# Giving step 8 of a Mamba chunk's products with C to GpSimd: eight and eight in strict turn, in place of nine on VectorE and seven on GpSimd

## What was changed

Step 8 leaves `BY_VECTOR` and thereby joins `BY_GPSIMD`. The odd steps stay with VectorE, and all even steps are GpSimd's. The semaphore counts follow from the lengths of the two lists, and TensorE makes eight spreads of C in a chunk in place of nine.

```diff
-BY_VECTOR = sorted([s for s in range(STEPS) if s % 2 == 1] + [8])
+BY_VECTOR = [s for s in range(STEPS) if s % 2 == 1]
 BY_GPSIMD = [s for s in range(STEPS) if s not in BY_VECTOR]
```

## The computation

```python
deltaA = jnp.exp(jnp.einsum('bld,dn->bldn', delta, A))
deltaBu = jnp.einsum('bld,bln,bld->bldn', delta, Bm, u)
def step(state, inp):
    dA, dBu, c_t = inp
    state = dA * state + dBu
    y = jnp.einsum('bdn,bn->bd', state, c_t)
    return (state, y)
_, ys = lax.scan(step, init, (deltaA, deltaBu, Cm))   # along the positions
y = ys + u * D
y = y * silu(res)
```

## The kernel as it stood

| | |
|---|---|
| median of 3 runs | 6715.78 us (6714.75 to 6724.28) |
| profiled execution | 6717.97 us, span 6716.2 us |
| busy in the whole span | PE 83%, DVE 75%, POOL 65%, ACT 48% |
| busy from 101 to 3980 us (3879 us, the Mamba chunks) | DVE 3350.16, POOL 3290.19, PE 3221.24, ACT 2605.33 us |
| granted TensorE clock there | 0.80 of full speed |
| POOL's waits from 100 to 3980 us | 470.1 us for a carry, 112.2 us for a sum in `psy` |
| DVE's waits there | 282.2 us for `da`, 93.9 us for delta's PSUM, 24.3 us for `c_spread` |

### One profiled run, no edit

How to read it: one execution, slowest core, us unless ns; L and a number is a source line. 1 busy time by engine, 2 the same in 40 slices (tenths; PEclk the granted TensorE clock), 3 DMA queues, 4 the chain that set the end, 5 groups by cost and what they waited for, 6 DMA issues and landing times. The chain is left out here.

```text
span 6716.2 us, 62421 instructions
## 1 busy us (share of the span) xinstructions
PE 5543.9 (83%) x16500; PEld 2243.0 (33%) x16500; DVE 5067.6 (75%) x5317; ACT 3213.0 (48%) x5160; POOL 4359.6 (65%) x1714
## 2 busy tenths in 40 slices
PE   6788888887888888888888859998789778649997
PEld 2222222222222222222222214444657434314443
DVE  4888888888888888888888869998676444414566
ACT  5666666666666666766666632222001122113222
POOL 4888888888888888888888860000578777763000
PEclk8787887887877878878778769999789888879998
DMA  3434344444344444443444434110210122121798
GB/s 90 101 92 111 89 108 98 98 105 101 92 105 95 104 102 95 107 99 93 102 98 104 98 113 161 50 56 32 54 43 21 35 48 50 39 42 45 267 359 300
DMA packets 302630, 672.14 MB, mean 100 GB/s; under 512 B 123490, under 2 KB 138338, under 8 KB 295810
## 3 DMA queue, kind: packets, MB, share of 16 engines
q1 hardware_dynamic: 249218, 563.45, 32.4%
q10 hardware_dynamic: 19584, 73.41, 2.7%
q0 software_dynamic: 33536, 32.32, 2.3%
HBM read 252.85 MB, written 147.65 MB: 60 GB/s over the span
## 5 line engine op out<-in xcount | busy, mean ns | idle before, releaser
L857 DVE TENSOR_TENSOR_SCAN hb<-da,carry,hb 128x512 f32<-128x512 f32 x2048 | 2476.1, 1266 | 320.7 <-ACT da L1108 292.2
L769 POOL TENSOR_TENSOR hb<-delta_du_by_state,b_by_state 128x2048 f32<-128x2048 f32 x512 | 2309.6, 4532 | 188.7 <-PE psy L983 112.2
L1108 ACT ACTIVATE da<-delta_du_by_state,a_by_state 128x512 f32<-128x512 f32 x2048 | 1376.6, 684 | 620.3 <-DVE hb L857 601.0
L774 POOL TENSOR_TENSOR hb<-hb,c_by_state 128x2048 f32<-128x2048 f32 x224 | 1011.3, 4515 | 471.0 <-ACT carry L1122 471.0
L983 PE MATMUL psy<-hb,fold 128*32 128x512 f32 x4096 | 703.1, 766 | 624.8 <-DVE hb L840 546.9
L1207 PE MATMUL e_up<-e_xn,w 128*128 128x512 f32 x2048 | 1008.8, 619 | 97.7 <-DMA e_xn<-x_normed 95.8
L1225 ACT ACTIVATE e_hid<-e_up,b 128x512 f32<-128x512 f32 x512 | 350.8, 687 | 1530.4 <-PE e_up L1207 1530.3
L1216 PE MATMUL e_down<-e_hid,w 128*128 128x512 f32 x2048 | 965.7, 596 | 22.9 <-ACT e_hid L1225 22.9
L840 DVE TENSOR_TENSOR hb<-hb,c_spread 128x2048 f32<-128x2048 f32 x288 | 652.4, 2265 | 24.8 <-PE c_spread L965 24.3
L1341 POOL DMA_INDIRECT src_rows<-node_src,s_idx x512 | 550.9, 1076 | 156.0 <-issue 156.0
L1207 PEld LDWEIGHTS e_up<-e_xn,w 128*128 128x128 f32 x2048 | 401.0, 200 | 566.8 <-issue 529.7
(11 more groups left out here) (319 smaller groups left out, 6232.7 us busy)
## 6 DMA issues: line engine op xcount, KB each, us to landing
delta_du_by_state<-delta_du SPq DMA_DIRECT2D x2048, 128.0 KB, 2.4
early_expert_outputs<-e_y ACTq DMA_DIRECT2D x128, 512.0 KB, 2.9
y_in<-early_expert_outputs SPq DMA_DIRECT2D x32, 2048.0 KB, 25.2
b_by_state<-b_c_rows SPq DMA_DIRECT2D x128, 256.0 KB, 5.0
y_gates<-gates SPq DMA_DIRECT2D x32, 1024.0 KB, 20.9
x_in<-in_x SPq DMA_DIRECT2D x32, 512.0 KB, 3.6
c_by_state<-b_c_rows SPq DMA_DIRECT2D x128, 128.0 KB, 5.5
x<-in_x SPq DMA_DIRECT2D x32, 512.0 KB, 3.6
```

Of the source, the lines that this page charges most:

```text
L769: g.tensor_tensor(hb[s % 4][:, :, :], rep[d % 2][:, :, 1, :], bt[par][:, gr:gr + 1, :].to_broadcast([P, QB, T]), ALU.mult).then_inc(dbu_ma ...
L774: g.tensor_tensor(hb[s % 4][:, :, :], hb[s % 4][:, :, :], ct[par][:, gr // 2:gr // 2 + 1, :].to_broadcast([P, QB, T]), ALU.mult).then_inc( ...
L857: v.tensor_tensor_scan(hb[s % 4][:, q, :], da[DA_OF[e]][:, :], hb[s % 4][:, q, :], carry[:, QB * d + q, gr:gr + 1], ALU.mult, ALU.add).the ...
L1108: f(da[DA_OF[e]][:, :], rep[d % 2][:, q, 0, :], ACT.Exp, scale=a_rep[:, QB * d + q, gr:gr + 1]).then_inc(da_made, 1)
```

## Forecast, written ahead of the run

It took the Mamba chunks to be bound through VectorE's scans and products and the small ScalarE and TensorE pieces between; up to 4.2 us a chunk, 2.4 kept, over 31 chunks gave 75 us: 6640 us, between 6590 and 6700.

## Timing with the edit

Run time went down by 0.75%.

The changed kernel takes 6667.86 us (median of 4 runs, 6663.73 to 6671.34) against 6717.3 us before (4 runs, 6714.75 to 6724.28): 49.4 us less, a ratio of 0.9925 with a 95% interval of 0.9907 to 0.9942. The forecast was 6640 us, between 6590 and 6700.

What follows compares the result with a forecast made beforehand.

Steps and rivals of the forecast that it cites:

- GpSimd's product fits into a hole: Mamba chunk, GpSimd at step 8: its 4.515 us product fits the 5.11 us wait for step 8's sum, averaging 3.6 us.
- the 2.27 us of its product: Mamba chunk, VectorE at step 8: without its product VectorE moves up by 2.27 us.
- the 1.95 us of wait for the spread: Mamba chunk, VectorE before step 9's product: the 1.95 us wait for its spread of C goes too.
- up to 4.2 us a chunk: VectorE's gain in a Mamba chunk: 2.27 us plus the 1.95 us spread wait, before anything comes back.
- the spread of step 9 stood behind the product and the sum of step 8: TensorE's order: step 9's spread waited behind step 8's product and sum, costing step 9's product 1.95 us.
- the two gains simply add: Mamba chunk, VectorE: 2.27 us and 1.95 us were added to up to 4.2 us a chunk.
- some comes back through ScalarE's tight softplus pieces and a nearly full GpSimd: Mamba chunk: tightly packed softplus pieces and GpSimd, busy 108 of 121 us, reduce up to 4.2 us to 2.4.
- 2.4 us for 31 chunks, 75 us: Whole Mamba block: net gain taken as 2.4 us for each of 31 chunks, 75 us.
- The way to a slower end: GpSimd's inputs for steps 11 and 12 come late, losing 1 to 2 us a chunk, near 6760 us; slower: 0.07.

## Review

### Why the prediction was right in direction and in range, and too high in gain

The cause of the 49 us is that moving the product of step 8 from VectorE to GpSimd shortened two paths at once that lead to VectorE's product of step 9: VectorE's own work, by its product of 2.26 us, and the broadcast of C for step 9 (the spread), which TensorE now makes before the projections of step 8 and no longer behind them. In the time of the kernel either alone is worth nothing: with only a quarter of the product left on VectorE but its spread kept the kernel took 0.9997 of the time before, with the full product but no spread for it 1.0007, and with both cuts, and GpSimd's work as before, 0.9906; the change itself took 0.9925. From VectorE's second normalisation to the product of step 9 it was 13.02 us before, 12.30 and 12.18 with one cut, 10.58 with both and 10.36 with the change. So each cut alone did win 0.72 or 0.84 us a chunk there, and both together 2.44, nearly 0.9 more than their sum. The rest of the chunk took 0.38 and 1.06 us back from the single cuts and 0.41 us from the double one. That the single cuts end at nothing is therefore only in part the two paths; the rest is time lost at other places of the chunk, and why it is lost there was not tried.

Which of the two paths ends last goes with the granted clock of TensorE. In the kernel before, 13 of the 29 whole chunks took 12.17 to 12.35 us for the stretch, at a mean granted clock of 0.79 to 0.84, and VectorE hardly waited for the spread; the other 16 took 13.5 to 14.2 us at 0.68 to 0.71, with a wait of 1.2 to 1.95 us. One chunk of each kind, then the stretch with a quarter of the product, where the spread comes last in nearly every chunk, then with the full product and no spread for it, where the clock doesn't matter (length, then busy us and instructions of PE, its weight loads, DVE, ACT and POOL, granted clock, DMA share, GB/s):

```profile
1735.81:1747.99 12.18, 11.01 (x44) 3.82 (x42) 12.18 (x11) 9.82 (x18) 10.04 (x3) 0.84 0.67 167
2100.95:2115.15 14.20, 13.95 (x44) 5.58 (x42) 12.26 (x10) 11.80 (x22) 9.09 (x3) 0.68 0.70 170
```

```profile
1850.43:1861.63 11.20, 10.95 (x44) 3.83 (x42) 10.66 (x10) 9.64 (x19) 9.11 (x3) 0.87 0.60 165
1974.61:1986.99 12.38, 12.13 (x44) 3.87 (x42) 10.66 (x10) 10.81 (x20) 9.10 (x3) 0.79 0.64 170
1607.63:1621.46 13.83, 13.58 (x44) 5.19 (x42) 10.66 (x11) 12.11 (x22) 9.09 (x3) 0.70 0.68 171
```

```profile
1612.13:1624.31 12.18, 11.49 (x42) 4.62 (x40) 12.18 (x11) 9.82 (x18) 7.53 (x3) 0.73 0.61 165
1855.04:1867.22 12.18, 8.97 (x42) 3.33 (x40) 12.18 (x11) 9.82 (x18) 10.07 (x3) 0.84 0.63 169
```

In the first two lines the same 44 TensorE instructions are busy for 11.0 and for 13.95 us. So with the full product VectorE's path is 12.2 us long in every chunk, and the spread's is 11.2 to 14.2 us, longer where the granted clock is lower.

Point by point:

- **That GpSimd's product fits into a hole and costs next to nothing: right.** With no product of step 8 on any engine the ratio was 0.9922, against 0.9925 with it on GpSimd, and a chunk was 0.16 us shorter. GpSimd's idle time for sums, 112.2 us, fell to 6.4 us, and its waits for carries by 94 us.
- **That VectorE wins the 2.27 us of its product and the 1.95 us of wait for the spread, up to 4.2 us a chunk: this term was mis-sized.** It measured 2.66 us: 13.02 less 10.36. The wait of 1.95 us was read from the one chunk where it is longest; over the block there were 24.3 us in 17 waits, 0.8 us a chunk, and in the other chunks the spread came in time. The stretch with the full product and no spread was 12.18 us, so of the 2.66 the spread gives 0.84 if it is taken away first, and the product then 1.82. The product's part is short of 2.18, the time from one start to the next, because a wait of 0.27 us for a decay appeared ahead of a scan of step 10.
- **That the spread of step 9 stood behind the product and the sum of step 8: half right.** It stood behind the sum, and the sum behind TensorE's projections of step 8, not behind the product: in the chunk read, the product had ended at 2108.49 us, and the sum began at 2111.18, when the projections were done.
- **That the two gains simply add: wrong in kind, though it did not show in the sum, since the change takes both.** They are two paths into one wait. With VectorE's work alone cut by 1.6 us a chunk, adding would give about that much; a chunk won 0.34 us.
- **That some comes back through ScalarE's tight softplus pieces and a nearly full GpSimd, 1.8 us of 4.2: the size was too large and the place wrong.** About 0.7 us of 2.66 came back, mainly at waits for TensorE at a chunk's head. GpSimd is busy 108 of 120 us and still held up no more than before, but for the last chunk. From one centring (L817) to the centring of `x` (L825), 14 of 29 chunks of the changed kernel took longer than the usual 26.15 us, most of them by 1.06 or 2.3 us; before, it was nine, six of them by 0.2 us or less. From 2 to 10 us behind the first of these centrings, in four chunks of the changed kernel (columns as above):

```profile
1301.70:1309.70 8.00, 6.59 (x22) 2.58 (x14) 8.00 (x7) 5.50 (x9) 8.00 (x2) 1.00 0.00 0
1420.80:1428.80 8.00, 6.39 (x22) 2.58 (x14) 8.00 (x7) 5.50 (x9) 8.00 (x2) 1.00 0.00 1
1539.30:1547.30 8.00, 6.18 (x14) 2.64 (x11) 8.00 (x7) 5.26 (x9) 8.00 (x2) 0.79 0.00 0
1659.60:1667.60 8.00, 6.25 (x14) 2.52 (x8) 8.00 (x7) 5.00 (x9) 8.00 (x2) 0.57 0.00 0
```

  From one centring to the next these chunks take 119.2, 118.4, 120.4 and 123.3 us, and the pattern repeats. Where the clock was still 0.57 or 0.79 there, the centring of `x` came 2.3 and 1.06 us later than in the other two, behind TensorE's matmuls. The same holds over the block: all chunks of the usual 26.15 us have a mean granted clock of 1.00 there, and all longer ones 0.57 to 0.79, nine before and 14 in the changed kernel. That there are more of them because of the chunk's new length was not tried.
- **The sum: 2.4 us for 31 chunks, 75 us; measured 1.93 us, 57.8 us over 30 chunks of 31, of which 49 were left.** The Mamba block ended 55.6 us earlier. The rest of the program, which the change does not touch, took 2728.9 us before and 2736.3 us after; in the eight profiles of this study it took 2723.9 to 2736.3 us, with no order that follows the kernels, so those 7.4 us are read as the scatter of that part.
- **The way to a slower end, inputs of steps 11 and 12 late for their scans: did not come, but for the last chunk.** VectorE's waits for GpSimd's inputs in the block were 28.4 us before and 38.0 us after. All but 4.4 us of the 38.0 are ahead of step 0 of a next chunk. The 4.4 us are in the last chunk, where the next chunk's projections are missing and VectorE is quicker: there the scans of steps 9, 11, 13 and 15 waited 0.5 to 1.7 us for their inputs, and before, one of them 0.5 us.

### What to carry to other kernels

Where a product or a copy moves between engines, look for what its old engine needed from a third: here a broadcast in TensorE's order, on time in 13 of 29 chunks and 1.2 to 1.95 us late in the others, with TensorE's clock, so that neither one chunk nor the average tells its cost. If a wait and a piece of work lead to the same next instruction, the gain of taking away both isn't the sum of the gains of each, and an experiment that takes away one may show little or nothing although that one is half the cause; the stretch itself shows it sooner than the total time, where a gain of 0.84 us a chunk was lost again elsewhere. And read a wait as a total over all its turns before it goes into a sum: 1.95 us in the chunk looked at was 0.8 us on average.

### What the runs showed of the hardware

**A VectorE product with both inputs in SBUF waits for GpSimd.** With C read from PSUM the 128x2048 product took 2.26 us; with C read from SBUF it took 4.12 us in the median and 4.26 in the mean, while GpSimd's operation beside it kept its 4.52 us. In the run with C from SBUF, VectorE and then GpSimd at step 8:

```profile
2131.33 4.12 DVE L845 TENSOR_TENSOR hb<-hb,c_by_state 128x2048 f32<-128x2048 f32 x1
```

```profile
2124.28 9.02 POOL L770 TENSOR_TENSOR hb<-delta_du_by_state,b_by_state 128x2048 f32<-128x2048 f32 x2
```

GpSimd's operation ends at 2133.30; 1.97 us of VectorE's 4.12 lie ahead of that and 2.15 behind it, about the length of an undisturbed product. In the merge stage, where GpSimd computes nothing, VectorE's products of two SBUF tensors of 128x1024 took 1.22 us, half of about 2.4. The Trainium skill, page SBUF — State Buffer, section "SBUF: two separate sides", says that a VectorE operation with two SBUF inputs and a GpSimd operation that reads SBUF share a pair of ports as an exclusive lock: whichever starts first has it for the whole instruction, and the other is blocked. The trace agrees: 1.97 + 2.15 us here and in 29 other chunks within 0.02 us, and 3.61 + 2.15 us in the first chunk. In the last chunk the product began 0.29 us ahead of the end of one GpSimd operation and also waited out the next, which began behind it; it took 6.90 us, so there, other than by that rule, the one that began later went first. The longer product is also why the spread of C into PSUM pays for itself in this kernel: the run with C from SBUF was 60 us slower.

**A stretch's length varies with the granted clock by more than this change wins.** The same 26 matmuls between the products of steps 13 and 15 were part of a stretch of 16.0 us at a clock of 0.86 and of 20.3 us at 0.71. The trace's records of the granted clock are at full or at half speed only, and the means here lie between because each stretch holds both. The Trainium skill, page TensorE: Matmul & The Clock Gate, section "Part 1: The HAM clock gate", says that the clock has two levels, 1.2 and 2.4 GHz, and the trace agrees. Of a local gain of 0.84 us a chunk 0.60 was lost here in one kernel, where this stretch averaged 18.46 us in place of 17.86.
